# A burst of four unread 512-column matmuls once per eight groups in the first layer of a two-layer graph network

## The chip, the cores and the metric

The kernel runs on one core of a Trainium2 chip, written engine by engine: each engine has its own list of instructions, and semaphores order them. The metric is the device time of one execution in microseconds. TensorE runs at one of two clocks, 1.2 or 2.4 GHz; the profile gives the granted clock as a share of the full one.

## The reference

3125 nodes with 160 features (64 scalars, 32 vectors of 3) and 100000 edges sorted by destination go through two message layers, each followed by a residual sum and a layer norm. All is float32.

```
h = gelu(edge_scalar_attr @ Wfc1 / sqrt(8))
h = gelu(h @ Wfc2 / sqrt(64))
w = h @ Wfc3 / sqrt(64)                      # [E, 192], four parts
gs, gv = f_s[edge_src], f_v[edge_src]        # gathered rows
mid0 = w0*gs*y0 ; mid1 = w3*dot(gv, y1)/sqrt(3)
mid2 = (w1*gs) x y1 ; mid3 = w2*gv*y0
ns0, ns1, nv2, nv3 = segment_sum(mid, edge_dst) / sqrt(32)
out = sc + alpha * (mid @ Wl2)               # first layer
x = layernorm(x + out)
...                                          # second layer: other weights and products,
x = layernorm(x + second)                    # summed by edge_src
```

## The kernel before

Edges are taken in tiles of 128, four tiles to a group (512 edges), 196 groups to a layer. The first layer makes one step per group on each engine, the second works on pairs of tiles. After the first layer the program takes another set of matmuls with the results of the first.

In the first layer TensorE's step `s` (function `fast`, inner function `step`) does, in this order:

- `layer1(s)`, L979: the first edge layer of group `s`, one matmul of 256 columns. It waits for the input (`ea8_in`) and for the second gelu of group `s-1` (`g2_done`).
- `window_sums(s-3)`, L964 and L967: four matmuls of 96 columns and four of 24 columns that sum the products of group `s-3` into a window of 24 nodes in `ps_g`. It waits for the selection matrices (`sel_ready`), the products (`prod_done`), both of VectorE, and for VectorE having taken the bank's earlier sums (`acc_done`).
- `layer2(s)`, L984: 256 columns, after ScalarE's first gelu (L816).
- `layer3(s-1)`, L991: four matmuls of 192 columns, after the second gelu (L820).
- once in eight steps, for one tile of 128 finished nodes: `update` at the end of step 0 (L1008 to L1012, six matmuls), `turn` at the end of step 4 (L1018 and L1019, two transposes, once VectorE has the normalised rows `x1b`), `project` at the end of step 6 (L1025 to L1028). Here and below "step 4" is short for a step whose number leaves the rest 4 when divided by 8. One round of TensorE's loop is eight steps; the first 24 steps and the last few are written out.

A float32 matmul shows as two MATMUL records and two LDWEIGHTS in the profile.

VectorE's step `s` makes `ohot` (L1226) and `sel` (L1229) as soon as the sums of group `s-2` are done, then the products (L1237 to L1249), the last of which is `prod_done`, and then adds the window of group `s-2` to the accumulator (`add_window`, L1254). In steps 0, 1 and 2 it also does the node work of a tile: `node_update` (L1298 to L1305), `node_scale` (L1322 to L1329) and `node_norm` (L1335 to L1349, which writes `x1b`).

ScalarE does the two gelus (L816, L820), and in steps 2, 3 and 4 spreads the finished rows of a tile; at the end of step 4 it sends them to memory by a DMA on its own queue (`send_rows`, L893). GpSimd issues four gathers per group (L756), after the products of the group four earlier. SyncE loads the edge attributes (L604) and writes helper tables.

Ahead of the sums of the very last group stand four matmuls of the same kind as those of the change (`idle_matmuls`, L108): the identity against a broadcast of itself, 128 x 512, whose result is not read. Others of this kind stand at the start of the kernel (four), between the layers (three) and behind the second layer (sixteen).

Of the kernel before, what the change touches and what calls it, by code (L numbers as in the profile page):

```python
# [54 lines left out]
ROW_PARTS = (range(0, 4), range(4, 7))  # L55
ROOT_AT = 6
CHUNK = (0, 32, 160)
WF2_PARTS = ((0, 0, 160, 32), (0, 32, 0, 64), (1, 0, 64, 96), (1, 96, 192, 32),
             (2, 0, 128, 32), (2, 32, 192, 32), (2, 64, 128, 32), (2, 96, 192, 32))
RP = 112  # L60
# [15 lines left out]
def since(eng, sem, count):  # L76

    if not isinstance(count, int) or count > 0:
        eng.wait_ge(sem, count)
# [25 lines left out]
def idle_matmuls(pe, bank, square, count, times=4):  # L105

    for _ in range(count):
        pe.matmul(bank, square, square.unsqueeze(1).to_broadcast([P, times, P]), start=True, stop=True)  # L108


def lagged(s, j, r, lag, unroll):

    return s - lag, j + (r - lag) // unroll, (r - lag) % unroll


def runs(u, total):

    return not isinstance(u, int) or 0 <= u < total


def gnn_kernel(nc, t, out):
    top = ExitStack()
    with top:
        def sb(ctx, name, shape, dt=F32):
            return ctx.enter_context(nc.sbuf_tensor(name, shape, dt))

        def pb(ctx, name, shape, dt=F32):
            return ctx.enter_context(nc.psum_tensor(name, shape, dt))

        def sem(ctx, name):  # L130
            return ctx.enter_context(nc.semaphore(name))
# [12 lines left out]
        ident = sb(top, "ident", [P, P])  # L144
# [339 lines left out]
        with ExitStack() as cs:  # L484
# [21 lines left out]
            ps_g = [pb(c2, f"ps_g{i}", [P, 512]) for i in range(2)]  # L506
# [9 lines left out]
            prod_done, agg_done, acc_done, cur_done = (sem(cs, n) for n in ("prod_done", "agg_done", "acc_done", "cur_done"))  # L516
# [64 lines left out]
            def _(sp):  # L581
# [69 lines left out]
                def load_hidden():  # L651
                    sp.wait_ge(wz, 3)
                    for h in range(2):
                        q = slice(S * h, S * h + S)
                        sp.dma_start(wf1[q, q], t["L1_gnn_W_fc1"]).then_inc(w_in4, 16)
                        for c, at, lo, n in WF2_PARTS:
                            sp.dma_start(wf2[q, c, at:at + n], t["L1_gnn_W_fc2"][:, lo:lo + n]).then_inc(w_in4, 16)
# [151 lines left out]
            def _(act):  # L809
# [46 lines left out]
                def weights_ro():  # L856
                    act.wait_ge(w_in4, 16 * (8 + 2 * len(WF2_PARTS)))
                    inv = 1.0 / 32.0
                    act.activation(ro_s[0:V, :], ro_raw[0:V, 0, :], ACT.Copy, scale=inv * 3.0 ** -0.5).then_inc(ro_ok, 1)
                    act.activation(ro_s[V:S, :], ro_raw[V:S, 0, :], ACT.Copy, scale=inv).then_inc(ro_ok, 1)  # L860
                    act.activation(ro_s[S:P, :], ro_raw[S:P, 0, :], ACT.Copy, scale=inv).then_inc(ro_ok, 1)
                    for k in range(2):
                        for q in range(4):

                            cross = q == 3 or (k == 1 and q == 1)
                            act.activation(ro_v[V * q:V * q + V, k, :], ro_raw[V * q:V * q + V, 1 + k, :], ACT.Copy,
                                           scale=inv * (2.0 ** -0.5 if cross else 1.0)).then_inc(ro_ok, 1)
# [92 lines left out]
            def window_sums(pe, r, ready):  # L960


                for k in range(G):
                    pe.matmul(ps_g[r][:, 0:4 * WIN], ta[:, r, k, :, :].rearrange("p a b -> p (a b)"),  # L964
                              sel[:, r, k, :, :].rearrange("p a b -> p (a b)"), start=k == 0, stop=k == G - 1)
                for k in range(G):
                    last = pe.matmul(ps_g[r][:, 4 * WIN:5 * WIN], tb[:, r, k, :, :].rearrange("p a b -> p (a b)"),  # L967
                                     ohot[:, r, k, :], start=k == 0, stop=k == G - 1)
                last.then_inc(ready, 1)

            @block.tensor
            def _(pe):
# [3 lines left out]
                def layer1(u, r, j):  # L976
                    pe.wait_ge(ea8_in[r], 16 * (j + 1))
                    since(pe, g2_done, u)
                    pe.matmul(ps_h1[:, :], w1[:, :], ea8[:, r, :], start=True, stop=True).then_inc(h1_ready, 1)  # L979

                def layer2(u, r):
                    pe.wait_ge(g1_done, u + 1)
                    since(pe, g2_done, u)
                    pe.matmul(ps_h2[:, :], w2[:, :], h1[:, r, :], start=True, stop=True).then_inc(h2_ready, 1)  # L984

                def layer3(u, r):
                    pe.wait_ge(g2_done, u + 1)
                    since(pe, prod_done, u - 1)
                    for k in range(G):
                        h = S * (k // 2)  # L990
                        last = pe.matmul(ps_w[r][:, k, 0:192], h2[h:h + S, r, P * (k % 2):P * (k % 2) + P],  # L991
                                         w3[h:h + S, :], start=True, stop=True)
                    last.then_inc(w_ready, 1)

                def update(u):

                    since(pe, y_done, u)
                    pe.wait_ge(part_done, u + 1)
                    node_sums(0, tile_sums[:, :, :])

                def update_last(u, k):

                    here = slice(u * P, u * P + P)
                    node_sums(k, acc[:, :, here])
# [10 lines left out]
                def turn(u, k):  # L1015

                    settled(pe, x1_done, u + 1, passed)
                    pe.transpose(ps_p[0:S, 2 * P * k:2 * P * k + P], x1b[:, k, 0:S], ident[:, :])  # L1018
                    pe.transpose(ps_p[0:96, 2 * P * k + P:2 * P * k + 2 * P], x1b[:, k, S:D], ident[:, :]).then_inc(tr_done, 1)  # L1019
# [11 lines left out]
                def fast():  # L1031
                    def step(s, j, r):
                        if runs(s, NGRP):
                            layer1(s, r % 2, j * (PER // 2) + r // 2)
                        u, _, ur = lagged(s, j, r, 3, PER)
                        if runs(u, NGRP):
                            if isinstance(u, int) and u == NGRP - 1:
                                idle_matmuls(pe, ps_h[:, :], ident[:, :], 4)
                            pe.wait_ge(sel_ready, u + 1)
                            pe.wait_ge(prod_done, u + 1)  # L1040
                            since(pe, acc_done, u - 1)
                            window_sums(pe, ur % 2, agg_done)
                        if runs(s, NGRP):
                            layer2(s, r % 2)
                        u, _, ur = lagged(s, j, r, 1, PER)
                        if runs(u, NGRP):
                            layer3(u, ur % 2)
                        tile = j - 2
                        if not isinstance(tile, int) or 0 <= tile < TIN:
                            if r == 0:  # L1050
                                if isinstance(tile, int) and tile == 0:
                                    pe.wait_ge(r_ok, 6)
                                    pe.wait_ge(wn_in2, 16 * 8)
                                update(tile)
                            if r == 4:
                                turn(tile, 0)
                            if r == 6:
                                project(tile, 0)
                    split_steps(pe, NGRP, 3, step, PER, peel=3 * PER)
                    pe.wait_ge(acc_done, NGRP)  # L1060
                    for u in range(TIN, LAST):
                        since(pe, y_done, u)
                        update_last(u, 0)
                        turn(u, 0)
                        project(u, 0)
                    since(pe, y_done, LAST)
                    for u in range(LAST, NT):
                        update_last(u, u - LAST)
# [89 lines left out]
                def window_gather(g, r, turn):  # L1158
# [3 lines left out]
                    for c in range(3):  # L1162
                        for k in range(G):
                            rows_k = slice(32 * k, 32 * k + 32)
                            last = pe.matmul(ps_x4[:, k, P * c:P * c + P], tabw[rows_k, r, CHUNK[c]:CHUNK[c] + P], hot[rows_k, r, :], start=True, stop=True)  # L1165
                    last.then_inc(x_ready, 1)
# [24 lines left out]
                with pe.If(ok):  # L1191
                    fast()
                    join()
                    pe.wait_ge(w_in4, 16 * (8 + 2 * len(WF2_PARTS)))
                    second_layer(window_gather, True)
                with pe.Else():
                    general()
                    nodes()
                    join()
                    pe.wait_ge(w_in4, 16 * (8 + 2 * len(WF2_PARTS)))  # L1200
                    second_layer(sweep_gather, False)
# [485 lines left out]
```

## Time and profile before

| | |
|---|---|
| median of three runs | 3282.9 us (3276.03 to 3289.61) |
| the profiled execution | 3285.87 us |
| its span, first to last instruction | 3283.0 us |
| mean granted clock of TensorE over the span | 0.742 |
| first layer | 99.1 to 1694.7 us |
| second layer | from about 1709 us |

The page gives for each engine the time in which it was busy, and for 40 equal slices of the span the busy share in tenths, with the granted clock of TensorE (`PEclk`) below. The windows view gives the same for stretches one chooses. The timeline lists instructions in order of time, those of one kind merged: start, length from first start to last end, engine, line, operation, output and inputs, how many records, and in brackets the idle time before with what ended it. Ends of matmuls are modelled and overlap the next one, so the distance between starts tells what a matmul costs.

### The profile page before, as it was taken

To read this page: it belongs to the slowest core of one execution; us is meant where nothing else is said; L and a number is where in the kernel's file an instruction comes from. 1 tells how busy PE (TensorE), PEld (TensorE's weight loads), DVE (VectorE), ACT (ScalarE), POOL (GpSimd) and SP (SyncE) were. 2 spreads that over 40 slices of the span, in tenths; PEclk is the share of its full clock that TensorE was granted. 3 is DMA by queue.
4 is the path that set the end of the run, shared out by engine and by line. 5 is a ranking of instruction groups with operands and counts; after the bars stand their busy time and mean duration, and the time that the engine had idled before them with its cause. 6 is when DMAs were issued, how large, how long until landed. Compare 5 with 4: busy or idle time off the path is not lost.

```text
span 3283.0 us, 78018 instructions
## 1 busy us (share of the span) xinstructions
PE 3150.1 (96%) x22818; PEld 2596.8 (79%) x22818; DVE 1897.0 (58%) x4945; ACT 881.2 (27%) x2126; POOL 2020.9 (62%) x1632
## 2 busy tenths in 40 slices
PE   7799999999999999999999999999999999999997
PEld 5577777777777777777778888888888888888884
DVE  4465555555555555555555666666666666666664
ACT  1111111111111111111114444444444444444442
POOL 4354444444444444444416888888888888888884
PEclk5555555555555555555569999999999999999999
DMA  4322222222222222222237888888888888888877
GB/s 137 106 68 74 71 71 72 78 73 71 74 79 71 69 72 78 72 70 72 80 85 142 139 141 139 140 140 140 140 139 139 141 140 140 140 139 141 141 137 170
DMA packets 392853, 355.62 MB, mean 108 GB/s; under 512 B 67408, under 2 KB 344144, under 8 KB 392432
## 3 DMA queue, kind: packets, MB, share of 16 engines
q0 software_dynamic: 150528, 141.40, 29.4%
q1 hardware_dynamic: 234304, 194.92, 21.8%
q10 hardware_dynamic: 7984, 18.86, 1.6%
q8 instruction: 17, 0.28, 0.0%
q14 instruction: 20, 0.16, 0.0%
HBM read 244.73 MB, written 135.90 MB: 116 GB/s over the span
## 4 chain that ended last, share of the span: by engine, by line
PE 81%; another core or an unknown queue 5%; issue 4%; DVE 3%; SPq 1%; DMA 1%; ACT 1%; POOL 1%; DVEq 1%; ACTq 0%; POOLq 0%
PE ps_g L964 10%; PE ps_w L1123 9%; PE ps_o L1141 9%; PE ps_g L967 8%; PE ps_w L991 8%; PE ps_d L1152 7%; PE ps_h L979 7%; PE ps_o L1139 6%; PE ps_x L1165 5%; PE ps_h L984 5%; PE ps_x L1098 3%; PE ps_p L1012 1%; DVE gat L1456 1%; DMA tab<-summed,sidx 1%
## 5 line engine op out<-in xcount | busy, mean ns | idle before, releaser
L776 POOL DMA_INDIRECT tab<-summed,sidx x784 | 1224.0, 1561 | 302.9 <-issue 234.2
L756 POOL DMA_INDIRECT gat<-f,gidx x768 | 745.9, 971 | 831.7 <-DVE tb L1249 611.3
L1464 DVE TENSOR_TENSOR gat<-ps_w,xg 128x768 f32<-128x768 f32 x392 | 375.4, 958 | 281.0 <-PE ps_w L1123 272.5
L1141 PE MATMUL ps_o<-ro_v,gat 128*128 128x96 f32 x3136 | 479.2, 275 | 0.0
L964 PEld LDWEIGHTS ps_g<-sel,ta 128*128 128x128 f32 x1568 | 344.2, 323 | 124.9 <-issue 114.5
L1141 PEld LDWEIGHTS ps_o<-ro_v,gat 128*128 128x128 f32 x3136 | 414.2, 192 | 0.0
L917 ACT ACTIVATE xg<-ps_x 128x768 f32<-128x768 f32 x392 | 296.4, 808 | 354.6 <-PE ps_x L1165 353.7
L964 PE MATMUL ps_g<-sel,ta 128*128 128x96 f32 x1568 | 390.6, 430 | 0.0
L1123 PE MATMUL ps_w<-hid,wf 64*128 64x128 f32 x4704 | 369.9, 290 | 2.0 <-ACT hid L918 2.0
L1139 PE MATMUL ps_o<-ro_s,gat 96*128 96x96 f32 x1568 | 327.8, 291 | 25.3 <-DVE msg L1475 11.2
L967 PEld LDWEIGHTS ps_g<-ohot,tb 128*128 128x128 f32 x1568 | 352.0, 328 | 0.0
L1123 PEld LDWEIGHTS ps_w<-hid,wf 64*128 64x128 f32 x4704 | 294.6, 188 | 70.3 <-issue 45.0
L967 PE MATMUL ps_g<-ohot,tb 128*128 128x24 f32 x1568 | 346.0, 373 | 0.0
L1152 PE MATMUL ps_d<-msg,gat 128*128 128x193 f32 x1568 | 332.3, 334 | 0.7 <-ACT summed L936 0.7
L991 PEld LDWEIGHTS ps_w<-w,h 64*128 64x128 f32 x1568 | 225.9, 322 | 126.7 <-issue 126.6
L991 PE MATMUL ps_w<-w,h 64*128 64x192 f32 x1568 | 325.2, 564 | 0.0
L1226 DVE TENSOR_TENSOR ohot<-pos,rel_f 128x96 f32<-128x96 f32 x196 | 50.8, 259 | 439.1 <-issue 185.3
L1139 PEld LDWEIGHTS ps_o<-ro_s,gat 96*128 96x128 f32 x1568 | 236.1, 190 | 80.9 <-issue 55.5
L820 ACT ACTIVATE h<-ps_h 128x256 f32<-128x256 f32 x196 | 75.1, 383 | 825.2 <-PE ps_h L984 481.5
L979 PE MATMUL ps_h<-ea,w 16*128 16x256 f32 x392 | 235.3, 701 | 52.7 <-ACT h L820 37.2
L1240 DVE TENSOR_TENSOR ta<-ps_w,gat 128x512 f32<-128x512 f32 x196 | 135.4, 691 | 205.2 <-PE ps_w L991 159.9
L1152 PEld LDWEIGHTS ps_d<-msg,gat 128*128 128x128 f32 x1568 | 247.8, 192 | 0.9 <-DVE msg L1475 0.9
(222 smaller groups left out, 3614.8 us busy)
## 6 DMA issues: line engine op xcount, KB each, us to landing
pre<-in_src_rows SPq DMA_DIRECT2D x196, 256.0 KB
pre<-feat SPq DMA_DIRECT2D x784, 36.0 KB
pre<-in_ea SPq DMA_DIRECT2D x196, 128.0 KB
feat<-fst ACTq DMA_DIRECT2D x25, 576.0 KB
gat<-f,gidx POOLq DMA_INDIRECT x784
hot_dst<-in_dst_rows SPq DMA_DIRECT2D x98, 128.0 KB
hot_dir<-sh_rows SPq DMA_DIRECT2D x98, 128.0 KB
dst_bc<-hot_dst SPq DMA_DIRECT2D x196, 64.0 KB
```

Of the source, the lines that this page charges most:

```text
L756: pool.indirect_dma_start(out=gat[:, r % 4, k, :], out_offset=None, in_=t["f0"], in_offset=bass.IndirectOffsetOnAxis(ap=gidx[:, r // 4, at ...
L776: pool.indirect_dma_start(out=t["tabs"][into[k]], out_offset=bass.IndirectOffsetOnAxis(ap=sidx[:, r, k:k + 1], axis=0), in_=summed[:, r, k ...
L917: act.activation(xg[:, r, 2 * i:2 * i + 2, :], ps_x4[:, 2 * i:2 * i + 2, 0:3 * P], ACT.Copy)
L964: pe.matmul(ps_g[r][:, 0:4 * WIN], ta[:, r, k, :, :].rearrange("p a b -> p (a b)"), sel[:, r, k, :, :].rearrange("p a b -> p (a b)"), star ...
L967: last = pe.matmul(ps_g[r][:, 4 * WIN:5 * WIN], tb[:, r, k, :, :].rearrange("p a b -> p (a b)"), ohot[:, r, k, :], start=k == 0, stop=k == ...
L979: pe.matmul(ps_h1[:, :], w1[:, :], ea8[:, r, :], start=True, stop=True).then_inc(h1_ready, 1)
L991: last = pe.matmul(ps_w[r][:, k, 0:192], h2[h:h + S, r, P * (k % 2):P * (k % 2) + P], w3[h:h + S, :], start=True, stop=True)
L1123: last = pe.matmul(ps_w4[:, h, P * c:P * c + P], wf2[rows_h, c, :], hid[rows_h, r // 2, at], start=True, stop=True)
L1139: pe.matmul(ps_o[:, k, 0:96], prod[0:96, ur % 2, k, 0, :], ro_s[0:96, :], start=True, stop=True)
L1141: last = pe.matmul(ps_o[:, k, 96 + 64 * c:192 + 64 * c], prod[:, ur % 2, k, 1 + c, :], ro_v[:, c, :], start=True, stop=True)
L1152: last = pe.matmul(ps_d[:, k, 0:LW], same[:, ur // 2, ur % 2 * 2 + k, :], msg[:, ur % 2, k, :], start=True, stop=True)
L1464: dve.tensor_tensor(prod[:, r % 2, :, :, :].rearrange("p k c e -> p k (c e)"), ps_w4[:, :, 0:3 * P], xg[:, r // 2, r % 2 * 2:r % 2 * 2 + 2 ...
```

## The change

A constant `HOLD = 4` is added. In TensorE's step of the first layer's fast path the wait for `acc_done` goes ahead of those for `sel_ready` and `prod_done`, and in step 1 of every eight four unread matmuls of 512 columns are written to the bank `ps_g` that the following sums then overwrite. The other engines' programs are the same. Lines behind the constant move by one, those behind the edit by three.

```diff
+HOLD = 4
...
                         if runs(u, NGRP):
                             if isinstance(u, int) and u == NGRP - 1:
                                 idle_matmuls(pe, ps_h[:, :], ident[:, :], 4)
+                            since(pe, acc_done, u - 1)
+                            if r == 1:
+                                idle_matmuls(pe, ps_g[ur % 2][:, :], ident[:, :], HOLD)
                             pe.wait_ge(sel_ready, u + 1)
                             pe.wait_ge(prod_done, u + 1)
-                            since(pe, acc_done, u - 1)
                             window_sums(pe, ur % 2, agg_done)
```

Since `u` must be a group's number, it is steps 9, 17, ... 193 that have a burst: 24 in all.

TensorE's loop in the first layer, step 1, before: `layer1`, then the sums of the group three earlier, `layer2`, `layer3`.

```order
L979 MATMUL ps_h<-ea,w 128x256 [waits g2_done,ea8_in1]
L1039 REGISTER_ALU
L79 REGISTER_ALU [waits prod_done,sel_ready]
L964 MATMUL ps_g<-sel,ta 128x96 [waits acc_done]
L964 MATMUL ps_g<-sel,ta 128x96 x3
L967 MATMUL ps_g<-ohot,tb 128x24 x4
L982 REGISTER_ALU
L984 MATMUL ps_h<-h,w 128x256 [waits g2_done,g1_done]
L991 MATMUL ps_w<-w,h 128x192 [waits prod_done,g2_done]
L991 MATMUL ps_w<-w,h 128x192 x3
```

The same place with the change:

```order
L980 MATMUL ps_h<-ea,w 128x256 [waits g2_done,ea8_in1]
L80 REGISTER_ALU
L109 MATMUL ps_g<-ident 128x512 [waits acc_done]
L109 MATMUL ps_g<-ident 128x512 x3
L1043 REGISTER_ALU
L965 MATMUL ps_g<-sel,ta 128x96 [waits prod_done,sel_ready]
L965 MATMUL ps_g<-sel,ta 128x96 x3
L968 MATMUL ps_g<-ohot,tb 128x24 x4
L983 REGISTER_ALU
L985 MATMUL ps_h<-h,w 128x256 [waits g2_done,g1_done]
L992 MATMUL ps_w<-w,h 128x192 [waits prod_done,g2_done]
L992 MATMUL ps_w<-w,h 128x192 x3
```

The burst stands between `layer1` and the sums, behind the wait for `acc_done` alone; the waits for the products and the selection have moved behind it, and everything after it is in the old order.

## Rows read from the trace of the kernel before

**Rows 1.** The page: busy us, and TensorE's granted clock in 40 slices.
```profile
PE 3150.1 (96%) x22818; PEld 2596.8 (79%) x22818; DVE 1897.0 (58%) x4945; ACT 881.2 (27%) x2126; POOL 2020.9 (62%) x1632
...
PEclk5555555555555555555569999999999999999999
```

**Rows 2.** Windows view: first layer, one period of it, second layer; columns as its first row says.
```profile
core 0: us, PE busy (x) PEld busy (x) DVE busy (x) ACT busy (x) POOL busy (x), PEclk, DMA share, GB/s
99.10:1694.70 1595.60, 1546.82 (x5975) 1190.06 (x5976) 851.40 (x2391) 193.74 (x662) 745.95 (x768) 0.51 0.27 74
...
995.20:1061.00 65.80, 64.07 (x247) 49.45 (x247) 35.48 (x101) 7.53 (x27) 30.69 (x32) 0.50 0.26 73
...
1743.20:3224.40 1481.20, 1451.60 (x16248) 1305.74 (x16246) 959.79 (x2332) 647.45 (x1366) 1211.46 (x776) 1.00 0.81 139
```

**Rows 3.** Timeline of TensorE, a plain group of the first layer.
```profile
1005.65 1.22 PE L979 MATMUL ps_h<-ea,w 16*128 16x256 f32 x2
1006.80 2.02 PE L964 MATMUL ps_g<-sel,ta 128*128 128x96 f32 x8
1008.61 1.79 PE L967 MATMUL ps_g<-ohot,tb 128*128 128x24 f32 x8
1010.23 1.20 PE L984 MATMUL ps_h<-h,w 128*128 128x256 f32 x2
1011.36 1.66 PE L991 MATMUL ps_w<-w,h 64*128 64x192 f32 x8
1012.95 1.22 PE L979 MATMUL ps_h<-ea,w 16*128 16x256 f32 x2
```

**Rows 4.** A raised stretch by windows, and timeline rows of another one.
```profile
1101.50:1104.80 3.30, 2.88 (x20) 2.26 (x19) 1.63 (x5) 0.38 (x1) 1.89 (x2) 1.00 0.57 193
...
643.98 0.71 PE L979 MATMUL ps_h<-ea,w 16*128 16x256 f32 x2
644.61 1.13 PE L964 MATMUL ps_g<-sel,ta 128*128 128x96 f32 x8
645.58 1.00 PE L967 MATMUL ps_g<-ohot,tb 128*128 128x24 f32 x8
647.81 1.22 PE L984 MATMUL ps_h<-h,w 128*128 128x256 f32 x2 [1.23 <-ACT h L816]
```

**Rows 5.** Timeline of TensorE: three of the bursts that the kernel already has.
```profile
1.85 5.62 PE L108 MATMUL ps_e<-ident 128*128 128x512 f32 x8 [1.85 <-POOL ident L289]
...
1692.87 3.68 PE L108 MATMUL ps_h<-ident 128*128 128x512 f32 x8
...
1705.07 4.77 PE L108 MATMUL ps_h<-ident 128*128 128x512 f32 x6
```

**Rows 6.** Windows view around those bursts, and of the setup.
```profile
5.80:12.50 6.70, 2.55 (x9) 1.10 (x8) 0.00 (x0) 1.84 (x3) 6.70 (x2) 1.00 1.08 221
12.60:31.00 18.40, 18.40 (x59) 14.24 (x58) 13.66 (x28) 5.85 (x15) 6.96 (x1) 0.50 0.87 279
...
1692.00:1702.10 10.10, 9.26 (x56) 6.95 (x55) 2.75 (x11) 1.32 (x9) 0.00 (x0) 1.00 0.00 0
1709.00:1719.20 10.20, 5.15 (x74) 3.70 (x72) 4.53 (x23) 3.58 (x6) 0.00 (x0) 1.00 0.93 234
```

**Rows 7.** Timeline of VectorE: first and last row of one step without waits.
```profile
1689.14 0.25 DVE L1226 TENSOR_TENSOR ohot<-pos,rel_f 128x96 f32<-128x96 f32 x1
...
1692.59 0.28 DVE L1254 TENSOR_TENSOR acc<-acc,ps_g 128x120 f32 x1 [0.17 <-issue]
```

**Rows 8.** Windows of VectorE's extra work in steps 0, 1, 2 (second column: length).
```profile
1672.85:1674.00 1.15, 1.03 (x5) 0.50 0.05 13
1680.15:1682.46 2.31, 1.92 (x13) 0.50 0.00 0
1687.80:1688.96 1.16, 1.00 (x6) 0.50 0.00 0
```

**Rows 9.** Timeline around a send of rows at the end of step 4.
```profile
640.69 1.20 PE L984 MATMUL ps_h<-h,w 128*128 128x256 f32 x2
...
642.95 0.34 ACTq L893 DMA_DIRECT2D feat<-fst  x1
...
652.56 0.38 ACT L820 ACTIVATE h<-ps_h 128x256 f32<-128x256 f32 x1 [4.80 <-remote]
...
653.09 1.19 PE L979 MATMUL ps_h<-ea,w 16*128 16x256 f32 x2 [2.47 <-ACT h L820]
```

**Rows 10.** Groups of GpSimd from 300 to 1600 us: busy, mean ns, idle before.
```profile
L756 POOL DMA_INDIRECT gat<-f,gidx x635 | 615.0, 969 | 686.1 <-DVE tb L1249 499.4 <-issue 186.7
```

## The prediction

> **What bounds the kernel now.** I read the page's slices first: TensorE's granted clock is 5 tenths through the first half of the span and 9 (full) in the second, and TensorE is busy in both [rows 1]. The windows view puts numbers on it. In the 1595.6 us of the first layer TensorE is busy 1546.8 us at a mean granted clock of 0.51, with VectorE at 851.4 us and GpSimd at 746.0 us; in the second layer the clock is 1.00 throughout [rows 2]. So the first layer is bound by a TensorE at the lower of its two levels (1.2 GHz), with much room in the other engines. The reader should see that TensorE was not idle for this: 97% busy and still slow.
>
> A plain group costs 7.30 us from one L979 to the same row of the next group. Its pieces, by their starts: L979 1.14, L964 1.81, L967 1.62 (with L964, 3.43 for the sums), L984 1.13, L991 1.59 [rows 3]. A period of eight groups takes 65.8 us [rows 2], the excess over 8 x 7.30 = 58.4 being the node matmuls of one tile (about 5.6) and waits (about 1.8).
>
> The layer does show the higher clock briefly. Scanned by windows it has five stretches of 3.4 us at 1.00; one stands [rows 4]. In one of them L979 took 0.63 us, L964 0.97, L967 1.00 by their starts: the sums in 1.97 us for 3.43. Halving the other two (0.57 and 0.80) gives 3.97 us for a group at the full clock against 7.30, so each microsecond of high clock saves about 0.84 us as long as nobody else holds TensorE. What ended that stretch is visible too: L984 waited 1.23 us for the activation of L816.
>
> **The change, part by part.** Four matmuls of 512 columns are 8 records. *Price of a burst.* All at the full clock they take 3.5 us (8 records in 3.68 us, whose modelled end lies over the next matmul), so at half the clock 7.0 us [rows 5]. These are the bounds. The start of the kernel has the very same burst from a cold state: 5.62 us, the clock being 1.00 from 5.8 us on though the burst began at 1.85 us [rows 5, 6]. So the clock rises about 3.9 us in; then 3.1 us of cold work remain, done in 1.5 us. I take 5.5 us, near the 5.62 of that row. There are 24 bursts (steps 9, 17, ... 193). None of it lies beside a wait of TensorE: in front of the sums of that step TensorE did not wait. ScalarE is done with its activation of L979 by then and sits; VectorE waits for the sums' end before the next select; GpSimd's gathers follow VectorE. All are delayed by the same 5.5 us, and all had slack.
>
> *The moved wait.* The wait for the accumulation of two groups earlier now stands ahead of those for selection and products. The three were all met before TensorE came to them; nothing is queued differently. Zero. Should it ever be late, the burst itself starts later and only the sums behind it suffer.
>
> *What the burst buys.* After it the clock is high. I follow one period of eight groups from the burst's end (time 0) at the hot prices: sums 1.97, then L984 and L991 1.37, then three groups of 3.97. TensorE reaches the two transposes at the end of step 4 at 15.3 us. VectorE's own step is 1689.14 to 1692.87, 3.73 us [rows 7], less than 3.97, so plain steps don't hold TensorE. But steps 0, 1 and 2 carry the node's extra work, 1.15, 2.31 and 1.16 us [rows 8]. VectorE starts step 0 when the sums end, at about 2.1, and has the normalised rows at 2.1 + (3.73 + 1.15) + (3.73 + 2.31) + (3.73 + 1.16) = 17.9 us. The transposes need these rows: TensorE waits some 2.5 us there, in a place where it never waited before. **What is late next is this wait**, and behind it a second one. The rows that ScalarE sends to memory in that step are followed by a late ScalarE: from the send at 642.95 to the L979 that waits for L820 at 653.09 go 10.1 us [rows 9]. I read that as independent of TensorE's clock, so a hot TensorE only arrives at it earlier. I expect the clock to fall at one of the two.
>
> *The sum.* At the low clock, from the start of the sums in step 1 to L984 of step 4 go 3 x 7.30 + 3.43 = 25.3 us, and to the send 2.3 more (640.69 to 642.95): 27.6. Hot: 1.97 + 3 x 3.97 = 13.9 to that L984 and about 1.6 to the send: 15.5. The gain is 12.1 us, less 5.5 for the burst: 6.6 us a period. The other 28 us of a period (from step 6 to the next burst) stay as they are. Twenty-two periods give -145 us. The first burst has no node work behind it and gains about 9 us, the last is cut off by the layer's end and gains about 3. Sum -157 us; from the profiled execution's 3285.9 us (span 3283.0) that gives 3129 us, and from the median of 3282.9 it would be 3126. I take 3129.
>
> *How sure is the hold?* That the clock stays up for these 15 us is the term I can't read directly. Near rows: after the opening burst the clock stayed high to 12.5 us, 6.7 us in which TensorE was busy only 2.6 us; around the burst at the layer's end it was high for 10.1 us with 9.3 us busy; after the three matmuls that open the second layer for 10.2 us with only 5.2 busy [rows 6]. Each of these ended after real waits. The five short stretches ended at once, each with TensorE waiting. Against it stands 12.6 to 31.0 us: busy 18.4 of 18.4 us with short matmuls of 64 and 96 columns, and the clock stayed at 0.50 [rows 6]. The layer's own mix has more columns per matmul than that, and the second layer, at 1.00 all the way, has waits of its own [rows 2]. I take the hold as lasting to the transposes.
>
> The Trainium skill, page "TensorE: Matmul & The Clock Gate", section "Why this matters for your kernels", says that a TensorE kept continuously busy gets its full clock and drops only after an idle gap. Rows 2 and 6 speak against it here (97% and 100% busy at 0.50); by that rule no burst would be needed, and with one the clock would last through all eight groups, the third rival below.
>
> **Rivals.**
> 1. *The hold is short, the burst is not repaid (slower).* The burst costs 7.0 us of cold work less what the high clock gives back. If it stays high for 3.4 us in all, as in each of the layer's five stretches, 1.5 us of burst and 1.9 us of sums are done hot: given back 1.5 + 1.6, net +3.9 us, x24 = +94 us: 3380. With 6.7 us, as at the start, given back 1.5 + 4.4, net +1.1 us: about 3310. It decides at about 8 us of hold. For it: all five stretches inside this very layer. Against it: each of them met a wait that the steps behind the burst don't have.
> 2. *A middling hold* of about 10 us, as at the layer's end: given back 1.5 + 7.1, net -1.6 us, x24 = -38 us: about 3248. Also where only some of the bursts hold.
> 3. *The clock holds through the period.* Then GpSimd is next: a gather with its issue takes (615.0 + 186.7) / 635 = 1.26 us [rows 10], four to a group, 40.4 us for eight groups; VectorE's is 8 x 3.73 plus some 7 = 37. With the late ScalarE perhaps 43 us for 65.8: -23 x 22, about 2780. Against it: two waits of 2 us and more in each period. Between this and my forecast lie cases in which the clock comes back up in part of the rest, 3050 or so.
> 4. *No effect:* bursts that end exactly as they cost. It needs a hold of 8 us, no more.
>
> **Numbers.** A difference of 0.5% (16 us) is about what a measurement of this kernel can tell from none. Forecast (hold to the transposes, 3060 to 3170, the ends being a burst of 3.5 to 7.0 us and a wait more or less): 55%. Middling: 17%, of which a third within 0.5%. Short hold, slower: 16%. Longer than forecast: 12%. Faster by over 0.5% is then 0.78, the same 0.07, slower 0.15. The range 3040 to 3275 leaves out the slower case and the full hold.
>
> **What would show it.** In the page after: the clock digits of the first half at about 6 to 7 tenths, not 5; first-layer length near 1440 us. In the timeline behind a burst: rows of L964 (now L965) at 0.97 us for three to four groups, then a wait of TensorE before the transposes on VectorE's x1b, then the clock at 0.50 until the next burst. A burst of 5 to 6 us. If instead L965 is back at 1.66 us one group after the burst, rival 1 is right; if GpSimd's idle time before gathers is gone, rival 3.

## The result and the profile after

| | before | with the change |
|---|---|---|
| median | 3282.9 us | 3307.5 us (3299.3 to 3333.9, 11 runs) |
| ratio | | 1.0096, 95% interval 1.0066 to 1.0126 |
| profiled execution, its span | 3285.87, 3283.0 | 3327.2, 3325.4 us |
| mean granted clock | 0.742 | 0.798 |

Of one kernel below (half the gathers, no burst) three of six executions were 2% slower at a lower clock, and its time is that of the three others. The profiled execution of the change is 20 us above its median.

The kernel is 1.0% slower; I had forecast 4.7% faster. Yet TensorE's clock is higher, as the change intended. The page of the changed kernel, first its busy time, then the granted clock in 40 slices:

```profile
PE 3018.1 (91%) x23010; PEld 2444.7 (74%) x23010; DVE 1890.4 (57%) x4945; ACT 880.6 (26%) x2126; POOL 2024.4 (61%) x1632
...
PEclk5565656666655666657668999999999999999999
```

TensorE does more work (192 records more) in less busy time: 3018.1 us for 3150.1 [rows 1]. The clock digits are mostly 6, with some 5; I had named 6 to 7 as the sign of success. But TensorE is busy 91% of the span and no longer 96%: what the clock saves comes back as idle time, and then some. The windows view of the changed kernel shows where. The rows are one period of eight groups, the raised stretch in it, and what follows that, with the columns of [rows 2]:

```profile
628.00:695.50 67.50, 59.90 (x255) 44.14 (x254) 34.23 (x99) 7.53 (x27) 31.20 (x32) 0.60 0.27 71
634.30:648.00 13.70, 12.02 (x85) 9.01 (x83) 9.25 (x32) 2.02 (x7) 5.01 (x6) 0.99 0.20 53
648.00:653.90 5.90, 0.00 (x0) 0.01 (x1) 0.71 (x4) 0.50 (x3) 2.77 (x3) 0.50 0.23 56
```

67.5 us stand where a period took 65.8 [rows 2]. The clock rises and holds for 13.7 us. Then come 5.9 us in which TensorE does nothing at all. The waits of TensorE, in total, with their number and the longest one, from 300 to 1650 us, name the wait. First the changed kernel:

```profile
PE ps_h L980 <- ACT h L821: 156.2, 24, 7.6
PE ps_h L980 <- issue: 23.4, 5, 4.9
```

and the kernel before in the same stretch:

```profile
PE ps_h L979 <- ACT h L820: 36.6, 19, 3.6
PE ps_h L984 <- ACT h L816: 3.6, 3, 1.3
```

It is one wait, for ScalarE's second gelu. In 19 of the periods it is 7.6 us long and stands in step 3, one step before the transposes that I took for the next thing to be late. The timeline of the changed kernel shows it (start, length, engine, line, and in brackets the idle time before):

```profile
629.35 6.09 PE L109 MATMUL ps_g<-ident 128*128 128x512 f32 x8
...
635.28 1.03 PE L965 MATMUL ps_g<-sel,ta 128*128 128x96 f32 x8
...
638.45 0.69 PE L980 MATMUL ps_h<-ea,w 16*128 16x256 f32 x2
...
641.47 0.95 POOL L757 DMA_INDIRECT gat<-f,gidx  x1 [8.79 <-DVE tb L1252]
...
642.35 0.69 PE L980 MATMUL ps_h<-ea,w 16*128 16x256 f32 x2
...
644.60 11.03 SPq L605 DMA_DIRECT2D ea<-in_ea  x2
644.78 0.68 PE L985 MATMUL ps_h<-h,w 128*128 128x256 f32 x2
...
645.48 0.28 DVE L1252 TENSOR_TENSOR tb<-ps_w,dot 128x128 f32<-128x128 f32 x1
646.68 0.94 POOL L757 DMA_INDIRECT gat<-f,gidx  x1 [0.30 <-issue]
...
650.43 0.95 POOL L757 DMA_INDIRECT gat<-f,gidx  x1 [0.30 <-issue]
653.40 0.38 ACT L821 ACTIVATE h<-ps_h 128x256 f32<-128x256 f32 x1 [9.93 <-remote]
653.52 0.26 DVE L1229 TENSOR_TENSOR ohot<-pos,rel_f 128x96 f32<-128x96 f32 x1 [5.00 <-remote]
653.92 1.19 PE L980 MATMUL ps_h<-ea,w 16*128 16x256 f32 x2 [7.61 <-ACT h L821]
```

Read it in this order. The burst costs 5.9 us, from L109 to the sums. Step 2, between the two L980, takes 3.90 us for 7.30. ScalarE's L821 needs the result of L985, which ends at 645.46. ScalarE is idle, nothing else is in its queue, and it starts at 653.40, 7.9 us late. VectorE's L1229, which needs only the end of the sums (about 644.9), starts at 653.52. So two idle engines, waiting for two different matmuls, both resume within 0.12 us of each other: I read this as TensorE's signals being late, and not ScalarE. GpSimd's work fills that time: it issues eight gathers without a pause from 641.47 to 651.38, and 2.0 us after the last one the signals are there. One more thing stands there. SyncE issues a load of edge attributes (L605) at 644.60, in the run of gathers and just before the first signal that comes late; its next one is at 655.3 (the row merges the two). Meanwhile TensorE idles, and its clock is back at 0.50.

Why eight? GpSimd had waited 8.79 us for the products behind the burst. A group's four gathers take 5.0 us of issue, a hot step 3.90 us, so the next products (645.48) are ready before the four are issued, and the two groups run together.

Averages of the distances between the L980 (L979) rows over eighteen periods give the account, in us:

| step | 0 | 1 | 2 | 3 | 4 | 5 | 6 | 7 | sum |
|---|---|---|---|---|---|---|---|---|---|
| before | 10.48 | 7.30 | 7.30 | 7.34 | 7.86 | 8.79 | 9.16 | 7.41 | 65.6 |
| changed | 10.48 | 10.18 | 3.90 | 11.15 | 8.22 | 6.17 | 9.41 | 7.33 | 66.9 |

The burst's step loses 2.9 us, step 2 wins 3.4, step 3 loses 3.8 to the wait, and step 5 gives 2.6 back (the waits of before stood there, and some periods show a raised group there). That is +1.2 us a period, about 22 us over these eighteen. The last burst of the layer, which both kernels have, starts at 1727.77 us for 1692.87 [rows 5], 34.9 us later; about 13 us thus fall on the first and last periods. It runs cold, 6.42 us for 3.68:

```profile
1727.77 6.42 PE L109 MATMUL ps_h<-ident 128*128 128x512 f32 x8
```

The other 5 us of the spans' 42.4 us difference lie behind it, and I did not trace them.

### The profile page after: what moved, and what is told of

It is laid out like the page before. It is cut to its first block, busy times and chain, and to the rows that moved or that the text cites. A ratio compares the mean times of both kernels' runs of the same rounds, so it can differ in the third digit from the quotient of the medians.

```text
span 3325.4 us, 78402 instructions
## 1 busy us (share of the span) xinstructions
PE 3018.1 (91%) x23010; PEld 2444.7 (74%) x23010; DVE 1890.4 (57%) x4945; ACT 880.6 (26%) x2126; POOL 2024.4 (61%) x1632
## 4 chain that ended last, share of the span: by engine, by line
PE 78%; another core or an unknown queue 8%; issue 4%; DVE 3%; DMA 2%; SPq 1%; ACT 1%; DVEq 1%; POOL 1%; POOLq 0%; ACTq 0%
PE ps_w L1126 9%; PE ps_o L1144 9%; PE ps_g L965 8%; PE ps_d L1155 7%; PE ps_g L968 7%; PE ps_w L992 6%; PE ps_o L1142 6%; PE ps_h L980 6%; PE ps_x L1168 5%; PE ps_g L109 4%; PE ps_h L985 4%; PE ps_x L1101 3%; PE ps_p L1013 1%; DMA tab<-summed,sidx 1%
## 5 line engine op out<-in xcount | busy, mean ns | idle before, releaser
L980 PE MATMUL ps_h<-ea,w 16*128 16x256 f32 x392 | 205.1, 617 | 211.7 <-ACT h L821 166.5
L1229 DVE TENSOR_TENSOR ohot<-pos,rel_f 128x96 f32<-128x96 f32 x196 | 50.8, 259 | 561.7 <-PE ps_g L968 328.6
L965 PEld LDWEIGHTS ps_g<-sel,ta 128*128 128x128 f32 x1568 | 279.6, 266 | 102.7 <-issue 93.0
L1142 PE MATMUL ps_o<-ro_s,gat 96*128 96x96 f32 x1568 | 328.0, 291 | 26.6 <-DVE msg L1478 13.7
L821 ACT ACTIVATE h<-ps_h 128x256 f32<-128x256 f32 x196 | 75.1, 383 | 985.6 <-PE ps_h L985 558.5
L965 PE MATMUL ps_g<-sel,ta 128*128 128x96 f32 x1568 | 315.2, 365 | 0.0
L968 PEld LDWEIGHTS ps_g<-ohot,tb 128*128 128x128 f32 x1568 | 282.9, 270 | 0.0
L980 PEld LDWEIGHTS ps_h<-ea,w 16*128 16x128 f32 x392 | 84.6, 267 | 268.2 <-issue 250.8
L968 PE MATMUL ps_g<-ohot,tb 128*128 128x24 f32 x1568 | 281.5, 325 | 0.0
L992 PE MATMUL ps_w<-w,h 64*128 64x192 f32 x1568 | 261.5, 469 | 0.0
L992 PEld LDWEIGHTS ps_w<-w,h 64*128 64x128 f32 x1568 | 180.7, 261 | 99.5 <-issue 99.5
```

Source lines behind the costliest of these rows:

```text
L1142: pe.matmul(ps_o[:, k, 0:96], prod[0:96, ur % 2, k, 0, :], ro_s[0:96, :], start=True, stop=True)
```

## The experiments

Ratios are to the kernel before, timed beside each run on the same chip. Times of different runs come from different chips, on which the kernel before took 3251 to 3283 us; so ratios compare better than times.

### What makes the signals late

**Half the gathers.** Two of each group's four gathers are left out from the fifth group on, with VectorE's wait adjusted; the other two tiles of a group keep the values of the first four groups. Once on the changed kernel, once on the kernel before.

```diff
-                    for k in range(G):
+                    for k in range(2):
...
-                    dve.wait_ge(gath[r], 16 * G * (j + 1))
+                    dve.wait_ge(gath[r], 64 + 32 * j)
```

> The changed kernel with two gathers a group where there were four (from the fifth group on; the products of two of four tiles use old rows). Theory A: the 7.6 us wait of TensorE in step 3 lasts until GpSimd's unbroken run of eight gathers is over, so with gathers of 2.5 us a group there is no such run, the wait is gone, the clock stays up to the transposes of step 4, and the time is near the 3129 us of the prediction: 3090 to 3160. Theory B: the wait comes from something else in step 3 (the clock, TensorE's own queue, the loads of SyncE) and stays: 3290 to 3310.

Measured: 3188.7 us, ratio 0.9759 (0.9732 to 0.9785); theory A had the mechanism, but its range ended at 3160. The wait in step 3 is gone from every period, steps 2, 3 (and the first part of 4) take 3.90 us each, and the period is 61.4 us. What stops TensorE now is the one wait that I had forecast, before the transposes:

```profile
PE ps_p L1019 <- DVE x1b L1348: 102.1, 21, 5.1
```

> The kernel before with two gathers a group where there were four (the products of two of four tiles use old rows). Theory A: its wait of 1.8 us a period after step 4 goes too, TensorE being the bound otherwise: 3283 - 20 x 1.8 = about 3247. Theory B: no change, 3283.

Measured: 3131 to 3139 us, ratio 0.9591 (0.9567 to 0.9615), a larger gain than either theory had. The profiled execution took 3207.1 us, so I read from it only that no late signal is left in it: without a burst too, the gathers cost waits. The waits are not the whole gain: the mean granted clock is 0.78 in these three executions, for 0.74 in the kernel before, with no burst in the layer.

Set side by side, the two runs say something more. With half the gathers the kernel with the burst in step 1 (3188.7 us) is some 50 us slower than the one without (3131 to 3139), on the same chip. So taking away the late signals does not by itself make this burst pay. And they say that gathers matter, not yet how: fewer gathers are fewer instructions and fewer bytes.

**Half the bytes, all the gathers.** Every gather fetches rows of 80 floats for 160. The other half of each row keeps the values of the first four groups.

```diff
-                            out=gat[:, r % 4, k, :], out_offset=None, in_=t["f0"],
+                            out=gat[:, r % 4, k, 0:80], out_offset=None,
+                            in_=t["f0"].rearrange("n (a d) -> (n a) d", a=2),
```

> The changed kernel with all its gathers, but each fetches rows of 80 floats (half a row, from a view of the same table with the same indices) for 160: the same number and timing of GpSimd's instructions, half the bytes. The other half of the rows keeps the first four groups' values, so the output is another one. Theory (the length of GpSimd's unbroken run of gathers holds TensorE's signals, whatever they carry): the run of eight and the wait of 7.6 us in step 3 stay, 3290 to 3325. Rival (the bytes moved, or the DMA engines' load, delay the signals): the wait goes or halves, as with two gathers of four (3189), 3190 to 3240.

Measured: 3300.9 us, ratio 1.0153 (1.0118 to 1.0189). The page's DMA rows show the bytes gone, first the changed kernel and then this one:

```profile
q0 software_dynamic: 150528, 141.40, 29.1%
```

```profile
q0 software_dynamic: 138240, 109.94, 26.5%
```

and the wait is untouched (these are this run's waits of TensorE, 300 to 1650 us):

```profile
PE ps_h L981 <- ACT h L822: 162.2, 24, 7.6
```

The number of megabytes is nearly the same as in the half-gather run (109.91), and the result is the opposite. Halving the bytes changes nothing, so they are not the cause.

**A pause between groups.** Before each group's gathers GpSimd waits until those of the group before have landed.

```diff
                     since(pool, prod_done, u - 3)
...
+                    pool.wait_ge(gath[(r - 1) % 4], 16 * G * (j * 4 + (r - 1) // 4 + 1))
+                    if not isinstance(u, int):
+                        pool.sem_inc(passed, 1)
```

> The changed kernel with every group's gathers waiting for the landing of the group before, so that no run is longer than four gathers; nothing left out. Theory A (unbroken runs of eight gathers hold TensorE's signals): the step-3 wait falls from 7.6 us to under 2, time 0.96 to 0.98 of before. Theory C (gathers hold TensorE whenever two groups of them come close in time, runs or not): the wait stays at 5 us or more, 1.00 to 1.01. Theory B (something else in step 3) was ruled out by the two-gather kernels.

> The kernel before with the same wait between groups of gathers. Theory A: the wait of 1.8 us a period behind step 4 gets shorter or goes, 0.985 to 1.0. Theory C: 1.0.

Measured: on the changed kernel 3196.2 us, 0.9816 (0.9750 to 0.9882); on the kernel before 3210.9 us, 0.9874 (0.9797 to 0.9951). In the first the 7.6 us wait is gone (17 waits for ScalarE's second gelu are left, of 2.0 us on average and 3.2 at most) and the period is 61.4 us. The second means that pacing alone is a gain. The two intervals overlap, so what the burst adds under pacing is not shown by this pair.

**One pause in eight groups.** The same wait, only where the run of eight has its middle.

```diff
+                    if r % 8 in (5,):
+                        pool.wait_ge(gath[(r - 1) % 4], 16 * G * (j * 4 + (r - 1) // 4 + 1))
+                        if not isinstance(u, int):
+                            pool.sem_inc(passed, 1)
```

> The changed kernel with one pause in eight groups: GpSimd waits for the landing of the group before ahead of the gathers whose group number leaves 5 when divided by 8, which is the middle of the run of eight gathers in every period of the change's trace. Output whole. Theory (an unbroken run of gathers holds TensorE's signals until about 2 us after its end, so two runs of four cost about 2 us each and not 7.6): the wait in step 3 falls from 7.6 us to 2 or so, the clock stays up through step 3, time 3150 to 3230, ratio 0.97 to 0.99. Rival (the backlog of gathers as a whole delays, and only pacing everywhere relieves it): the wait stays near 7 us or moves to the next step, 3280 to 3330.

Measured: 3240.0 us, ratio 0.9962 (0.9942 to 0.9981); a smaller gain than I expected. The timeline of this run:

```profile
487.69 0.94 POOL L761 DMA_INDIRECT gat<-f,gidx  x1 [8.15 <-DVE tb L1256]
...
491.44 1.17 POOL L761 DMA_INDIRECT gat<-f,gidx  x1 [0.30 <-issue]
493.96 0.38 ACT L825 ACTIVATE h<-ps_h 128x256 f32<-128x256 f32 x1 [4.26 <-remote]
494.48 0.67 PE L984 MATMUL ps_h<-ea,w 16*128 16x256 f32 x2 [1.94 <-ACT h L825]
495.11 0.95 POOL L761 DMA_INDIRECT gat<-f,gidx  x1 [2.50 <-DMA gat<-f,gidx]
```

With the run cut to four, ScalarE resumes 1.35 us after its end, before the next gathers start, and the wait in step 3 is 1.94 us for 7.61. One pause at one place took the long wait away there, so the long wait needs the unbroken run. But GpSimd's backlog is only put off: the gathers that follow merge into runs of eight and twelve, TensorE waits up to 5.3 us in steps 5 to 7, and the period is 63.4 us.

**Two pauses, HOLD = 2.**

```diff
-                    if r % 8 in (5,):
+                    if r % 8 in (5, 6):
```

> HOLD = 2 and pauses ahead of the gathers of the groups that leave 5 and 6 when divided by 8; output whole. Theory (only the runs beside the hot stretch matter): as the fully paced run with HOLD = 2 (3185, ratio 0.978) or a little better, since GpSimd is free to catch up elsewhere: ratio 0.970 to 0.982. Rival (runs of eight then form at other places and stop TensorE there): ratio 0.985 to 1.0.

Measured: 3214.2 us, ratio 0.9906 (0.9868 to 0.9943): the rival. The backlog comes out as one longer run still. In this run's timeline sixteen gathers follow each other from 558.54:

```profile
558.54 1.27 POOL L761 DMA_INDIRECT gat<-f,gidx  x1 [3.18 <-issue]
...
566.38 0.67 PE L984 MATMUL ps_h<-ea,w 16*128 16x256 f32 x2 [0.45 <-issue]
...
578.29 0.95 POOL L761 DMA_INDIRECT gat<-f,gidx  x1 [0.30 <-issue]
581.41 0.38 ACT L821 ACTIVATE h<-ps_h 128x256 f32<-128x256 f32 x1 [15.18 <-remote]
581.85 1.22 PE L989 MATMUL ps_h<-h,w 128*128 128x256 f32 x2 [11.57 <-ACT h L821]
```

The three waits shown here, 1.94 us beside four gathers, 7.61 beside eight and 11.57 beside sixteen, look like a rule by length, with ScalarE back 1.4 to 2.2 us after the run's end. The other runs of gathers don't bear it out (300 to 1600 us, waits of 0.8 us and more). In the kernel before TensorE waits beside 20 of 145 runs of four. In the kernel with one pause it waits beside 16 of 30 runs of eight, for 2.2 us at most, and in that with two pauses beside all 18 runs of twelve, for 2.4 to 4.8 us with one of 10.3. A long run is needed for a long wait, but it doesn't bring one.

**A rival that no run tests.** I count TensorE's signals for the two gelus from 300 to 1500 us whose matmul ended 3 us or more into a run of gathers and before its end; late is a gelu that starts more than 0.8 us after its matmul and after ScalarE's instruction before. In the fourteen traces of kernels with all gathers, where neither SyncE nor ScalarE had issued a DMA since the run began, 4 of 291 signals were late; where one had, 320 of 513. In runs of five gathers and more it is 2 of 59 against 150 of 181. With half the gathers, where SyncE and ScalarE issue the same DMAs, 1 of all 951 signals was late. So it may take both, a run of gathers and a DMA issued by another engine within it, such as the load at 644.60 in the timeline above. No run moved those DMAs, so this is a coincidence in time and not a shown cause.

### How long the clock holds

**The burst in step 5**, so that no transposes follow for seven steps; then the same with half the gathers (as above, the rest of the rows not fetched).

```diff
-                            if r == 1:
+                            if r == 5:
```

> The burst in step 5, right behind the transposes, instead of step 1, all gathers kept. If what cuts the hot stretch is the pile-up of gathers and not the place, the clock rises in step 5, TensorE is held in step 6 or 7 for 5 to 8 us and the clock falls there: 1.0 to 1.02 of before. If the place in step 1 was the fault, the stretch lasts to the next transposes seven steps on: under 0.9.

Measured: 3275.6 us, ratio 1.0055 (1.0022 to 1.0088). The clock is up for 17.1 us a period, and the wait, 6.3 us long, stands at the end of step 7: it moved with the burst, away from the send of rows and from the node work.

> The burst in step 5 with two gathers a group where there were four (two of four tiles use old rows). With no pile-up of gathers the clock should hold from step 5 to the wait before the transposes of the next step 4, seven groups later; two such stretches of 37.5 us stand in the two-gather kernel without bursts. A period then takes about 5.5 + 7 x 3.9 + 3 + 9.3 = 45 us for 65.8: about 2800. If the hold has a length of its own (20 us), about 3150.

Measured: 2831.5 us beside 3256.2, one run. The windows view, one period and a stretch in it:

```profile
343.60:388.95 45.35, 40.52 (x257) 29.41 (x255) 33.50 (x100) 7.54 (x27) 16.05 (x17) 0.92 0.27 77
343.60:363.00 19.40, 19.40 (x141) 15.28 (x139) 16.28 (x52) 4.40 (x16) 8.54 (x9) 1.00 0.28 78
```

The clock stays at 1.00 for 37.5 us of some 46, through six steps of 3.9 to 5.7 us, and falls only where TensorE waits 4.8 to 5.1 us before the transposes. So the ordinary mix of matmuls holds the full clock while nobody stops TensorE for long. Half the gathers without a burst took 3131 to 3139 us, so by these two runs (the one here is a single execution on another chip) the burst in step 5 is worth some 300 us where no signal is late. No kernel with all its gathers reached that.

**Step 5 with pacing.** The pause before every group, as above, and the burst at `r == 5`.

> The burst moved from step 1 to step 5, and GpSimd waiting before each group's gathers until the previous group's have landed; the output is whole. Theory (TensorE's signals reach the other engines late behind a long run of gathers, and a run of four holds them only about 2 us): the step-1 burst with pacing was stopped by the wait of 2 to 5 us before the transposes of step 4, some 20 us after it. From step 5 the next such wait is seven steps away, so the high clock should hold through steps 6, 7, 0, 1, 2 and 3 (3.9 to 5.9 us each) as in the kernel with half the gathers, 2831. Pacing sets a floor on a hot step of about 7 us for GpSimd (four gathers of 1.26 and 2.5 us of landing), so steps may be held to that and TensorE wait in small pieces: 2950 to 3080, clearly faster than the same pacing with the burst in step 1 (3196). Rival (it is the number of bytes or gathers in all, not their coming in a long run): TensorE is stopped in step 7 or 0 as without pacing, about 3200 to 3270.

Measured: 3208.0 us, ratio 0.9802 (0.9756 to 0.9849). The expectation of 2950 to 3080 was wrong, though I had named the floor. GpSimd's rows in the hot stretch of this run:

```profile
504.28 0.94 POOL L760 DMA_INDIRECT gat<-f,gidx  x1 [2.48 <-DMA gat<-f,gidx]
...
511.85 0.95 POOL L760 DMA_INDIRECT gat<-f,gidx  x1 [2.86 <-DMA gat<-f,gidx]
```

A paced group takes 7.57 us (5.0 of issue, some 2.5 of landing), more than a cold step's 7.30. It is not a floor that bites now and then: after two hot steps VectorE waits for gathers, so its copy of the finished node is late, and TensorE stands before `update`:

```profile
PE ps_p L1012 <- DVE acc L1365: 33.0, 12, 4.5
```

**Transposes one step later.** In addition `turn` and VectorE's `node_turned` stand in step 5.

```diff
-                            if r == 4:
+                            if r == 5:
                                 turn(tile, 0)
```

> The run with pacing and the burst in step 5, and in addition the transposes of the node work and VectorE's copy of them one step later (end of step 5, not 4), so that TensorE should come to them after VectorE has the rows; the output is whole. Theory: the fall of the clock in step 4 was caused by the wait of 2 to 5 us before the transposes; now no such wait is left and the clock stays at 1.00 for most of the first layer, limited by pacing: about 2850 to 3000, and 50 to 150 us faster than the run without this part. Rival (the clock falls by itself some 20 to 37 us after a burst): the same time as the run without this part, with the clock falling at the same distance from the burst.

Measured: 3346.6 us, ratio 1.0217 (1.0163 to 1.0272), the slowest of all. This was a poor design: `project` in step 6 needs VectorE's copy of the transposes, which I had put just ahead of it. TensorE waits there in every period, 10 us after the clock rose, and the clock falls:

```profile
PE ps_p L1029 <- issue: 59.7, 14, 4.3
PE ps_p L1029 <- DVE xt_v L1360: 26.6, 6, 4.6
```

It does say one thing. The raised stretch ended after 10 us here, 13.7 in the change, 17.1 and 37.5 with the burst in step 5, 20.5 with half the gathers, nearly always at a wait of 4 us and more and at no set distance from the burst. Shorter waits did both: after 1.94 us L984 still took 0.67 us in the run with one pause (above), after 1.91 us the same matmul took 1.19 us in the paced run, at 425.32. In the paced kernel with HOLD = 2 (below) the clock was at 1.00 from 460.0 to 470.2 us and fell there, after one wait of 1.79 us. Whether the clock would hold through a period without such a wait was not shown by any run.

### What the burst and the moved wait cost

The change with its constant at 0, then at 2:

```diff
-HOLD = 4
+HOLD = 0
```

> The change with HOLD = 0: only the wait for the accumulator is moved ahead of the two others, no burst. Both theories: no difference, 3283 within 0.3%, clock 0.51 in the first layer and the same stalls as in the kernel before. If it is slower by as much as the change (1.0%), the moved wait and not the burst is the cause.

Measured (HOLD = 0): 3276.1 us, ratio 1.0003 (0.9973 to 1.0032). The moved wait costs nothing.

```diff
-HOLD = 4
+HOLD = 2
```

> The change with HOLD = 2: half the burst, 3.5 us at the low clock. From the three bursts of before the clock rises 2 to 4 us into one. Theory: a burst of 3.5 us ends before the clock rises in most periods, and costs its 3.5 us with nothing given back: 24 x 3.5 = 84 us more than before, less 43 us (the 1.8 us of waits a period that longer steps take in), about 3320 to 3365. Rival (what raised the clock was already near in this mix, and a shorter burst is enough): clock 1.00 for a good 10 us after each burst as in the change, and then the same stall behind eight gathers, 3260 to 3300.

Measured (HOLD = 2): 3298.3 us, ratio 1.0057 (1.0026 to 1.0088). My theory fell. The clock rose in 19 of 24 periods, with 1.5 us less for the burst's step on average (8.66 for 10.18), and 18 of these then met the same wait, 16 of them for 7.6 us. Four matmuls were more than was needed to raise the clock, in most periods.

**Pacing with HOLD = 2.** Both edits as above.

> The paced version of the change (GpSimd waits for the landing of a group's gathers before it issues the next, output whole) with HOLD = 2 for 4. With HOLD = 2 alone 15 or so of 24 bursts raised the clock, at 1.4 to 3.2 us less for the burst's step. Theory: paced, those hot stretches are worth as much as with four matmuls (steps 2 and 3 at 3.9 and 5.9 us) and cost less: about 3150 to 3190, at or a little below the 3196 of the paced change. Rival (pacing itself fixes the period at about 59 us for GpSimd, or the shorter burst raises the clock too seldom): 3195 to 3240.

Measured: 3185.0 us, ratio 0.9783 (0.9739 to 0.9828), a period of 61.3 us. It is the fastest of the kernels that gather everything, though its interval overlaps those of the paced change with four matmuls (0.9750 to 0.9882) and of the paced kernel with the burst in step 5 (0.9756 to 0.9849).

**Bursts in steps 1 and 5, paced, HOLD = 2.**

```diff
-                            if r == 1:
+                            if r in (1, 5):
```

> Full pacing, HOLD = 2, bursts in steps 1 and 5; output whole. Theory (GpSimd's pace with pauses, about 7.4 us a group, is a floor of 59 us a period against 60.3 in the paced run with HOLD = 2): nearly nothing more to win, ratio 0.970 to 0.985, with TensorE now in short waits all over. Rival (the floor is lower): the clock is up for most of a period and the time falls to 3050 or less, ratio under 0.95.

Measured: 3188.0 us, ratio 0.9809 (0.9786 to 0.9832), as the theory had it. Twice as many bursts buy nothing: the period is 61.7 us, and 8 x 7.4 to 7.6 us of GpSimd are 59 to 61.

## Why the prediction was wrong

- **Bound by TensorE at the low clock:** right. With half the gathers, a TensorE at 1.00 for most of a period took the kernel from about 3135 to 2831 us.
- **Price of a burst, 5.5 us:** 5.9 us here, 6.1 in the row's own length. Right within 0.4 us.
- **A hot group 3.97 us:** 3.90. Right.
- **The moved wait, zero:** right (HOLD = 0, ratio 1.0003).
- **"GpSimd's gathers follow VectorE. All are delayed by the same 5.5 us, and all had slack":** this is the step that failed. I counted GpSimd as a rate, 40.4 us for eight groups, and let it matter only if the clock held through the whole period (rival 3). The price for this was in my own [rows 10]: four gathers of 1.26 us are 5.0 us, against a hot step of 3.97. So the first two hot steps join their gathers into a run of eight, even though GpSimd is idle most of the period. As a rate that would have cost nothing; what costs is that TensorE's signals come only after the run: 7.6 us in step 3, in place of the slack that I had assumed. What holds them is open.
- **"A late ScalarE" after the send, "independent of TensorE's clock":** misread. In [rows 9] the mark in brackets is `remote`, as in the wait of after, the burst in step 5 moved such a wait to a step without a send, and with half the gathers the sends stay and no signal is late. So it was most likely the same effect, and it depends on when gathers run, so on TensorE's pace. The send may have a part in it as a DMA issued within a run of gathers: in the kernel before 15 of 16 such signals behind a send were late (counted as above).
- **The hold, to the transposes at 15.3 us:** not reached in the changed kernel. It ended one step earlier, at 13.7 us, by a wait of 7.6 us that I had not listed at all. With half the gathers it came out as I wrote: 3.90, 3.90, and a wait at the transposes, of 5 us where I had 2.5. That run gained 2.4% on the kernel before, where I had forecast 4.7, and lost 1.7% against the same half of the gathers without a burst. So the forecast gain of a burst in step 1 was not seen even where its hold was.
- **The sum:** forecast -6.6 us a period. Steps 1 to 4 came to +3.7 (33.45 for 29.80). The wait itself is 7.6 of the 10.3 us between the two; the rest is mainly step 4, 8.22 us, that was never hot.
- **Small slips:** L979 is 1.15 us by its starts in [rows 3], not 1.14, and no row gives the "some 7" us of VectorE in rival 3; [rows 8] add up to 4.6. Neither decides anything.

None of my rivals had it. The slower one came closest in time (3310 for a hold of 6.7 us), but by a short hold. The hold was 13.7 us, well past the 8 us at which I had it decide, and the kernel was slower still, so that near hit is luck.

The Trainium skill, page "TensorE: Matmul & The Clock Gate", section "Why this matters for your kernels", which I had set against rows 2 and 6, is right on one half here: in the change TensorE had been idle for 4.3 us or more at each of the 27 falls between 150 and 1560 us. On the other half the trace still disagrees: periods of TensorE without any wait mostly stay at 0.50 until a burst of wide matmuls comes.

## What to carry to other kernels

Before you speed up one engine in stretches, compare each partner's work for one step with the new, shorter step, not its total with the total: 5.0 us of gathers in a 3.9 us step join into a run, however idle GpSimd is over the whole. Measure such a change also against the same kernel without it when something else is taken out: with half the gathers the burst in step 1 still lost. Where two idle engines resume together from waits for different instructions, look for what delays the signals, not for a late engine. Pauses between groups of indirect gathers were a gain here with and without a burst (0.9816 and 0.9874).

## What the hardware did that I had not expected

- TensorE's signals to ScalarE and VectorE arrived late beside some unbroken runs of GpSimd's indirect gathers: a wait of 7.6 us in 19 periods of the change, with half the bytes as with all, and none with half the gathers. Of signals sent 3 us or more into such a run nearly all came at once if no DMA of SyncE or ScalarE had been issued within it (4 of 291 late), and most came late if one had (320 of 513). A signal less than about 2 us into a run still came through at once (L980 of 642.35, ScalarE's activation at 643.08 in the change). The Trainium skill, page "SBUF — State Buffer", section "SBUF: two separate sides", has contention only at the port shared by GpSimd and VectorE and at the DMA side's ports; no run here shows whether either has a part in it. What inside the chip holds the signals stays open; the runs show that halving the bytes does not help and that breaking the run does.
- The clock, once raised, held for 37.5 us through the same short matmuls with which TensorE stays at 0.50 when it comes from there.
- Two wide matmuls of the same kind, 3.5 us at the low clock, were enough to raise it in 19 of 24 places.
